# ScalarE's silu for every silu, decays two states at a time, and products of neighbouring states added on GpSimd

**Profile.** How to read it: one execution, slowest core, us unless ns; L and a number is a source line. 1 busy time by engine, 2 the same in 40 slices (tenths; PEclk the granted TensorE clock), 3 DMA queues, 4 the chain that set the end, 5 groups by cost and what they waited for, 6 DMA issues and landing times. The chain is left out here.

```text
span 1196.0 us, 14723 instructions
## 1 busy us (share of the span) xinstructions
PE 936.4 (78%) x4488; PEld 593.2 (50%) x4488; DVE 868.8 (73%) x1265; ACT 533.7 (45%) x1159; POOL 579.9 (48%) x449
## 2 busy tenths in 40 slices
PE   3467667887987999799979897999889878767714
PEld 1022233566555655565646654665556556666501
DVE  2286988888889689969897889888997984333210
ACT  1534534535553546454554555465536433422301
POOL 1164557345664367545664556456744672231041
PEclk9678889999999999899989999999999999998956
DMA  4110113446444445443444435345444463464400
GB/s 117 36 62 36 54 45 129 138 162 204 140 146 155 141 135 191 146 158 126 162 165 162 161 135 188 133 153 181 143 158 155 163 202 124 142 214 152 126 29 9
DMA packets 81536, 160.72 MB, mean 134 GB/s; under 512 B 12337, under 2 KB 55442, under 8 KB 81458
## 3 DMA queue, kind: packets, MB, share of 16 engines
q1 hardware_dynamic: 77362, 151.38, 38.2%
q0 software_dynamic: 4096, 8.40, 2.2%
HBM read 143.35 MB, written 16.38 MB: 134 GB/s over the span
## 5 line engine op out<-in xcount | busy, mean ns | idle before, releaser
L556 POOL TENSOR_TENSOR hc<-h,c_rows 128x1024 f32<-128x1024 f32 x128 | 306.6, 2395 | 310.2 <-DVE h L1002 263.6
L1002 DVE TENSOR_TENSOR_SCAN h<-decay,carry,bank 128x512 f32<-128x512 f32 x256 | 327.5, 1279 | 25.6 <-ACT decay L586 0.9
L827 PE MATMUL bank<-hc,ident 128*128 128x512 f32 x512 | 266.8, 647 | 0.0
L994 DVE TENSOR_TENSOR bank<-dx,bank 128x512 f32<-128x512 f32 x256 | 177.2, 692 | 48.9 <-PE bank L771 40.7
L790 PEld LDWEIGHTS bank<-xsT,w_tile 128*128 128x128 f32 x960 | 130.1, 206 | 117.6 <-issue 108.3
L790 PE MATMUL bank<-xsT,w_tile 128*128 128x128 f32 x960 | 144.7, 298 | 51.7 <-DVE th_gate L1011 38.7
L586 ACT ACTIVATE decay<-delta,a_neg 128x512 f32<-128x512 f32 x256 | 169.4, 713 | 0.4 <-DVE delta L1183 0.3
L1011 DVE SCALAR_TENSOR_TENSOR th_gate<-th_gate,bank 128x512 f32<-128x512 f32 x120 | 81.2, 676 | 107.2 <-ACT th_gate L617 106.3
L617 ACT ACTIVATE th_gate<-bank 128x512 f32<-128x512 f32 x120 | 71.5, 596 | 179.3 <-PE bank L790 178.9
L827 PEld LDWEIGHTS bank<-hc,ident 128*128 128x128 f32 x512 | 105.0, 206 | 82.9 <-issue 76.7
L801 PE MATMUL bank<-xsT,w_tile 128*128 128x128 f32 x960 | 134.5, 286 | 0.0
(11 more groups left out here) (157 smaller groups left out, 1066.5 us busy)
## 6 DMA issues: line engine op xcount, KB each, us to landing
w_tile<-in_L_attn_experts SPq DMA_DIRECT2D x120, 768.0 KB, 4.4
c_rows<-c_dram SPq DMA_DIRECT2D x64, 512.0 KB, 5.1
xs<-xs_dram SPq DMA_DIRECT2D x120, 64.0 KB, 3.9
ys_dram<-ys SPq DMA_DIRECT2D x120, 64.0 KB, 4.1
x_in<-in_L_attn_hidden_states SPq DMA_DIRECT2D x8, 256.0 KB, 2.9
out<-y_out SPq DMA_DIRECT2D x8, 256.0 KB, 2.4
xs_dram<-h SPq DMA_DIRECT2D x2, 960.0 KB, 6.4
xs_dram<-hn,slot POOLq DMA_INDIRECT x64
```

The lines of the kernel that those rows point to most:

```text
L556: pool.tensor_tensor(out=hc[:, n % 2, :, :], in0=h[:, n % 2, :, :], in1=c_rows[:, m % 2, n % 2 * T:(n % 2 + 1) * T].unsqueeze(1).to_broadc ...
L827: last = pe.matmul(state_bank[half][:, :], ident[:, :], hc[:, n % 2, half, :], start=False, stop=(n == NS - 1))
L994: dve.tensor_tensor(out=u_bank[:, :], in0=dx[q][:, half, :], in1=b_bank[:, :], op=ALU.mult).then_inc(u_ready, 1)
L1002: dve.tensor_tensor_scan(out=h[:, n % 2, half, :], data0=decay[:, n % ND, half, :], data1=u_bank[:, :], initial=carry[q][:, n, half:half + ...
```

**Old kernel.**

| what | value |
|---|---|
| median of three runs | 1194.38 us (1192.89 to 1195.23) |
| the profiled execution: its own time / its span | 1197.71 us / 1196.0 us |
| PE busy | 936.4 us (78%) |
| PEld busy | 593.2 us (50%) |
| DVE busy | 868.8 us (73%) |
| ACT busy | 533.7 us (45%) |
| POOL busy | 579.9 us (48%) |
| DMA | 134 GB/s mean |
| granted TensorE clock | 0.916 |

**Reference program.**

```python
xi, z = split(rmsnorm(x) @ in_proj_w)                    # 256 channels each
xi = silu(causal_conv4(xi) + conv_b)
dbc = xi @ x_proj_w                                      # 64 for delta, 16 for B, 16 for C
delta = softplus(dbc[:64] @ dt_proj_w + dt_proj_b)
h[n] = exp(delta * A[n]) * h[n] + delta * xi * B[n]      # over time, for 16 states n
y = sum_n h[n] * C[n] + D_skip * xi
out = (y * silu(z)) @ out_proj_w
ye = (silu(hs @ Wg[e]) * (hs @ Wu[e])) @ Wd[e]           # expert e, for the tokens that chose it
```

**Change tried.** ScalarE's Silu function takes the place of tanh in stage D, for the convolution and for z. VectorE's products at L1011 and L1165, ScalarE's additions and copies around them (L657, L669, L707) and GpSimd's product at L540 go, and so do the folded factors of one half. ScalarE computes the decays of two states at every fourth unit in place of one at every second. GpSimd, having multiplied the second state of a pair, adds the two products, and TensorE adds each pair by one matmul for each half, in units of their own. The buffer for scanned states grows from two to three, that for products from two to four. The order inside the units of TensorE changes, and the split of B and C into bfloat16 parts needs one copy less.

```diff
+NHB = 3
+NC_BUF = 4
...
-    "C_last": 0, "C_gate": 2, "B_init": 3, "C_squares": 5, "C_norm": 6, "C_route": 9, "C_choose": 10, "C_expo": 10, "C_slots": 11,
-    "C_weigh": 12, "C_scatter": 12,
+    "C_last": 0, "C_gate": 2, "B_init": 3, "C_squares": 5, "C_norm": 6, "C_route": 9, "C_choose": 10, "C_expo": 13, "C_slots": 11,
+    "C_weigh": 14, "C_scatter": 12,
...
-        h = sb("h", [P, 2, NH, T])
+        h = sb("h", [P, NHB, NH, T])
...
-        hc = sb("hc", [P, 2, NH, T])
+        hc = sb("hc", [P, NC_BUF, NH, T])
...
-                wait(pool, added, s.count("B", NS, n - 1))
-                pool.tensor_tensor(out=hc[:, n % 2, :, :], in0=h[:, n % 2, :, :],
+                if n % 2 == 1:
+                    wait(pool, added, s.count("B", NS // 2, m - 1))
+                total = s.count("B", NS, n)
+                pool.tensor_tensor(out=hc[:, total % NC_BUF, :, :], in0=h[:, total % NHB, :, :],
                                    in1=c_rows[:, m % 2, n % 2 * T:(n % 2 + 1) * T].unsqueeze(1).to_broadcast([P, NH, T]),
                                    op=ALU.mult).then_inc(hc_ready, 1)
+                if n % 2 == 1:
+                    pool.wait_ge(hc_ready, total + 1)
+                    pool.tensor_tensor(out=hc[:, total % NC_BUF, :, :], in0=hc[:, total % NC_BUF, :, :],
+                                       in1=hc[:, (total - 1) % NC_BUF, :, :], op=ALU.add).then_inc(paired, 1)
...
-                    act.activation(th_gate[:, i % 2, :], g_bank[:, :], ACT.Tanh, scale=0.5).then_inc(th_gate_ready, 1)
+                    act.activation(silu_gate[:, i % 2, :], g_bank[:, :], ACT.Silu).then_inc(silu_ready, 1)
...
-                        act.wait_ge(misc_filled, s.misc(f"A_xi{half}") + 1)
-                        act.activation(conv[:, half, :], misc[:, :], ACT.Identity,
-                                       bias=b_conv[:, half:half + 1]).then_inc(conv_ready, 1)
-                        take(f"A_xi{half}", s, th_conv[:, half, :], misc[:, :], func=ACT.Tanh, scale=0.5,
-                             bias=half_b[:, half:half + 1])
+                        take(f"A_xi{half}", s, act_x[:, half, :], misc[:, :], func=ACT.Silu,
+                             bias=b_conv[:, half:half + 1])
...
-                        take(f"A_z{half}", s, gate_z[q][:, half, :], misc[:, :])
...
-                        act.activation(th_z[:, half, :], gate_z[q][:, half, :], ACT.Tanh, scale=0.5).then_inc(th_z_ready, 1)
+                        take(f"A_z{half}", s, gate_z[q][:, half, :], misc[:, :], func=ACT.Silu)
...
-                    n = k // 2 + 2
-                    if k % 2 == 1 and s.has("B") and n < NS:
-                        decays(s, "B", n)
-                    if k % 2 == 1 and s.has("A") and n >= NS:
-                        decays(s, "A", n - NS)
+                    if k % 4 == 1:
+                        for n in (k // 2 + 2, k // 2 + 3):
+                            if s.has("B") and n < NS:
+                                decays(s, "B", n)
+                            if s.has("A") and n >= NS:
+                                decays(s, "A", n - NS)
...
-            def add_state(s, stage, n):
-
-                pe.wait_ge(hc_ready, s.count(stage, NS, n + 1))
-                for half in range(NH):
-                    last = pe.matmul(state_bank[half][:, :], ident[:, :], hc[:, n % 2, half, :], start=False,
-                                     stop=(n == NS - 1))
-                last.then_inc(added, 1)
+            def add_pair(s, k, half):
+
+                if s.has("C") and k == WHEN["C_last"] + 1:
+                    stage, m = "C", NS // 2 - 1
+                elif s.has("B") and k > 3 and k % 4 == (1, 3)[half]:
+                    stage, m = "B", (k - 5 - 2 * half) // 4
+                else:
+                    return
+                pe.wait_ge(paired, s.count(stage, NS // 2, m + 1))
+                add = pe.matmul(state_bank[half][:, :], ident[:, :], hc[:, s.count(stage, NS, 2 * m + 1) % NC_BUF, half, :],
+                                start=False, stop=(m == NS // 2 - 1))
+                if half == NH - 1:
+                    add.then_inc(added, 1)
 
             def iteration(s):
                 for k in range(UNITS):
+                    if s.has("B") and k == WHEN["B_init"]:
+                        start_states(s)
+                    for half in range(NH):
+                        add_pair(s, k, half)
...
-                        if k % 2 == 1 and k < UNITS - 1:
-                            spread_b(s, "B", (k + 1) // 2)
...
+                    if s.has("B") and k % 2 == 0 and k < UNITS - 2:
+                        spread_b(s, "B", k // 2 + 1)
...
                     if half == 0:
-                        wait(dve, carried, s.count("B", NS, n - 1))
-                        wait(dve, hc_ready, s.count("B", NS, n - 1))
...
+                        wait(dve, carried, s.count("B", NS, n + 1 - NHB))
+                        wait(dve, hc_ready, s.count("B", NS, n + 1 - NHB))
...
-            def tile_silu(s, stage, g):
-
-                i = tile_at(g, 1)
-                if i is not None:
-                    dve.wait_ge(th_gate_ready, s.count(stage, NT, i + 1))
-                    dve.scalar_tensor_tensor(out=th_gate[:, i % 2, :], in0=th_gate[:, i % 2, :], scalar=1.0,
-                                             in1=g_bank[:, :], op0=ALU.add, op1=ALU.mult).then_inc(silu_ready, 1)
...
-                if k == WHEN["A_silu"]:
-                    for half in range(NH):
...
-                        dve.scalar_tensor_tensor(out=act_x[:, half, :], in0=th_conv[:, half, :], scalar=1.0,
-                                                 in1=conv[:, half, :], op0=ALU.add, op1=ALU.mult).then_inc(act_x_ready, 1)
```

More of the change, by code:

```diff
@@ L65 @@
 WHEN = {
-    "C_last": 0, "C_gate": 2, "B_init": 3, "C_squares": 5, "C_norm": 6, "C_route": 9, "C_choose": 10, "C_expo": 10, "C_slots": 11,
-    "C_weigh": 12, "C_scatter": 12,
+    "C_last": 0, "C_gate": 2, "B_init": 3, "C_squares": 5, "C_norm": 6, "C_route": 9, "C_choose": 10, "C_expo": 13, "C_slots": 11,
+    "C_weigh": 14, "C_scatter": 12,
     "E_gather": 22, "E_combine": 28,
-    "F_act": 8, "F_norm": 21,
-    "A_load": 7, "A_squares": 10, "A_norm": 11, "A_silu": 18, "A_one": 19, "A_gate": 20,
+    "F_act": 9, "F_norm": 21,
+    "A_load": 7, "A_squares": 10, "A_norm": 11,
     "A_split": 24, "A_soft": 25, "A_delta": 27, "A_dx": 27, "C_store": 28, "C_rows": 29,
@@ L135, in build @@
         b_conv = sb("b_conv", [P, NH])
-        half_b = sb("half_b", [P, NH])
         w_x = sb("w_x", [P, NH, R + 2 * NS])
@@ L177, in build @@
         halo = [sb(f"halo{q}", [P, NTAP - 1]) for q in range(2)]
-        conv = work[:, 0:NH, :]
-        th_conv = work[:, NH:, :]
-        th_z = sb("th_z", [P, NH, T])
+        bc_parts = sb("bc_parts", [3 * 2 * NS, 2, T])
         act_x = sb("act_x", [P, NH, T])
@@ L184, in build @@
         bc = [sb(f"bc{q}", [3 * 2 * NS, T], BF16) for q in range(2)]
-        bc_full = th_z[0:3 * 2 * NS, 0, :]
-        bc_rest = th_z[0:3 * 2 * NS, 1, :]
-        bc_mid = sb("bc_mid", [3 * 2 * NS, T], BF16)
+        bc_full = bc_parts[:, 0, :]
+        bc_rest = bc_parts[:, 1, :]
         bc_rest2 = tokens[0:3 * 2 * NS, :, :].rearrange("p j d -> p (j d)")
@@ L237, in build @@
         xsT = sb("xsT", [P, 2, P])
-        th_gate = sb("th_gate", [P, 2, FFN])
+        silu_gate = sb("silu_gate", [P, 2, FFN])
         hid = sb("hid", [P, 2, FFN])
@@ L275, in build @@
         ss1_ready, ms1_ready, rstd1_ready, xn_ready = sem("ss1_ready"), sem("ms1_ready"), sem("rstd1_ready"), sem("xn_ready")
-        halo_ready, halo_saved, conv_ready, act_x_ready = (
-            sem("halo_ready"), sem("halo_saved"), sem("conv_ready"), sem("act_x_ready"))
+        halo_ready, halo_saved = sem("halo_ready"), sem("halo_saved")
         centred, centred2, w_in_scaled = sem("centred"), sem("centred2"), sem("w_in_scaled")
-        th_z_ready, th_one_ready, gate_z_ready = sem("th_z_ready"), sem("th_one_ready"), sem("gate_z_ready")
         rest_ready, mid_ready, rest2_ready, bc_ready = sem("rest_ready"), sem("mid_ready"), sem("rest2_ready"), sem("bc_ready")
@@ L285, in build @@
             sem("carried"), sem("added"))
+        paired = sem("paired")
         y_ready, ss2_ready, ms2_ready, rstd2_ready, hn_ready, acc_init = (
@@ L300, in build @@
             sem("x_turned"), sem("xT_taken"), sem("y_filled"), sem("y_taken"), sem("gate_filled"), sem("up_filled"))
-        th_gate_ready, silu_ready, hid_ready = sem("th_gate_ready"), sem("silu_ready"), sem("hid_ready")
+        silu_ready, hid_ready = sem("silu_ready"), sem("hid_ready")
         stats_ready, mv_ready, var_ready, rstd_ready, x1_ready, h_act = (
@@ L535, in iteration @@
                         normalize(s, "F", y_out, mv2, rstd_b, rstd_b_ready, y_out, centred2, y_out_ready)
[L536 to L541, removed]
                     if s.has("A") and k == WHEN["A_dx"]:
@@ L600, in keep_carry @@
```

(78 more changed lines are left out.)

**Forecast.** VectorE and TensorE, each 85% busy, were taken to bound the kernel together; 1194 us less 109 us of VectorE's work plus 25 us of new waits gave 1110 us, between 1060 and 1170.

**After the run.** Change in run time: +6.2%.

The changed kernel takes 1270.89 us (median of four runs, 1264.30 to 1273.75) where the kernel before took 1194.81 us beside it: a ratio of 1.0619, with a 95% interval of 1.0560 to 1.0677. It is slower by 76 us.

What follows compares the result with a forecast made beforehand.

Steps and rivals of the forecast that it cites:

- 109 us of VectorE's work: VectorE loses the 120 expert products, 81 us, and 16 convolution products, 28 us; together 109 us off the time.
- 25 us of waits: Allowance for table loads and decays holding up silus and copies on ScalarE: 25 us of new VectorE and TensorE waits.
- The decays run units ahead of their scan, so most loads should fall into its idle time: On ScalarE, 64 pairs of decays cost 164 us of table loads, mostly hidden because decays are computed early.
- hold ScalarE for 4.1 us, behind which silus and copies queue: In ScalarE's queue, four decays of 0.714 us and a table load take 4.1 us, delaying silus and copies.
- 1194 - 109 + 25: Whole kernel: the former time less VectorE's saved work plus new waits of VectorE and TensorE gives 1110 us.
- The prediction's way to the other side: All 164 us of loads lie in the loop of gate matmul, silu and product: 1249 us; slower had chance 0.15.
- 154 were forecast: GpSimd gains 64 additions, estimated at the 2.4 us of its products, 154 us.
- the 133 forecast: TensorE loses half of its adding matmuls, about 133 us of 266.8.

**Why the prediction was wrong.**

The prediction was 1110 us, between 1060 and 1170, faster with a chance of 0.83; the kernel takes 1271 us. It took 109 us of VectorE's work off the time, let most of ScalarE's table loads fall into ScalarE's idle time, and added 25 us of waits for what is left of them.

**The main cause is ScalarE's queue, in which table loads and pairs of decays stand in front of the silu and the copies that every expert tile needs.** Silu has another table than the decays' exponential, so the trace has 132 loads of 1.283 us in place of 30. With Tanh in Silu's place and nothing else altered, the loads fell to 30 and the time to 1199 us: the loads cost 72 us, 0.7 us for each of the 102. With the decays one state at a time instead of two in a row, Silu kept, the time fell to 1227 us although the loads rose to 236: the pairs cost 44 us. (VectorE's waits for silu alone do not show these 44 us: from 210 to 1008 us their sum rose from 107.9 to 162.9 us, while the wait put down to the up matmul, 44.9 us with pairs, left the list.) With both undone it was 1175 us, 96 us less than the changed kernel. A third and smaller cause is TensorE's order: with the additions and the rows of B back behind the transpose the changed kernel took 1251 us, 20 us less.

**The step that failed** is "The decays run units ahead of their scan, so most loads should fall into its idle time", with the 25 us put for the rest: loads and pairs cost 96 us. The first half was right: the trace names no decay among what the scans waited for. But ScalarE works in order, and the question was not when the decay is needed but what queues behind it. The prediction named that queue ("hold ScalarE for 4.1 us, behind which silus and copies queue") and made it too short and too cheap. In the trace of the changed kernel one such stretch runs from 632.48 to 642.14 us, 9.7 us with three loads, four decays and the softplus, and VectorE waits 8.09 us behind it; over the stretch from 210 to 1008 us the wait for silu alone, for its tanh before, grew from 36.6 to 107.9 us. ScalarE's share of 50% said nothing of this: from 633 to 643 us ScalarE was busy for 9.81 of 10 us. The page of the Trainium skill "ScalarE: Activation LUTs", section "Table sets: the hidden batching unit", says to batch activations by table set rather than by function. The pairing does that, 132 loads instead of 236, and here the time goes the other way by 44 us: the measurement decides.

**The second step that failed** is the sum itself, "1194 - 109 + 25": it credits all of VectorE's saved work to the time, and has no term for TensorE's new order. VectorE did lose 105 us of work. But with loads, pairs and TensorE's order all undone, and VectorE's shorter work kept, the kernel took 1156 us: 40 us were gained, not 109. Of the reason the traces show this much: VectorE and TensorE, each busy for 85% before, take turns by way of ScalarE, in the order product, down matmul, copy, transpose, copy, gate matmul, silu, product. In that run, from 210 to 1008 us, VectorE waits 57 us for the up matmul and 54 us for the row of B, where the kernel before had waits of 36.6 us for tanh and 22.3 us for the row of B as its longest. What exactly holds the remaining 70 us was not separated and stays open; GpSimd's additions and TensorE's lower clock are in that run too.

**The prediction's way to the other side was nearer, and too low.** It gave 1249 us if all 164 us of loads lay in the loop of gate matmul, silu and product. The loop was the right one, but that the sum came near is luck: it took full loads and full gain, where the loads cost 72 us (102 more of them, 131 us long, not 164) and 40 us of the gain are there, and it had neither the pairs nor TensorE's order.

**What held.** GpSimd's additions took 151 us (154 were forecast) and are no net loss against TensorE's: with TensorE adding both products instead, the kernel took 1288 us, 17 us more. TensorE's adding matmuls fell from 266.8 to 159.6 us, 107 us instead of the 133 forecast, since one now takes 716 ns on average and not 647.

**TensorE's clock is not the main cause.** It fell from a mean of 0.916 to 0.845, and the trace shows it at 0.51 behind a stretch in which TensorE had waited for ScalarE. But with loads, pairs and order undone it was 0.853, hardly higher, and the kernel took 1156 us; with the order alone undone it was 0.829, lower still, and the time was 20 us shorter. What the lower clock costs by itself was not separated.

**What to carry to other kernels.**

Before giving a busy in-order engine a new function, list what stands behind each instruction in its queue and who waits for that: an engine that is idle half of the time can still be late at the one place that counts, and batching work that isn't urgent lengthens the wait of what is. Saved work on one of two engines that take turns at 85% each may be worth only a part of its length: here 40 of 109 us came, net of all else that stayed changed. And the order of an engine's work in a unit is part of a change: additions and rows of B put ahead of the transpose cost 20 us here, although VectorE's wait for the row was 44 us shorter that way, since the transpose has ScalarE's copy, the gate matmul, silu and the product behind it.

**What the runs showed of the hardware.**

A switch of ScalarE's table took 1.31 us from the end of one activation to the start of the next, of which the load is 1.28: the load at 632.48 us followed an activation that ended at 632.46, and the first decay started at 633.77. The page of the Trainium skill "ScalarE: Activation LUTs", section "What ACT_TABLE_LOAD costs", gives 1283 ns for the load, which agrees, and about 1380 ns of drain on top, 2.66 us for a switch; no such second part shows in this trace, and the measurement decides.

TensorE's clock fell behind a single long stretch of ScalarE: busy for 2.98 of 10 us from 633 to 643 us, TensorE then had a mean granted clock of 0.51 from 643 to 649 us, near its level of 1.2 GHz, and the eight gate matmul instructions of a tile took 2.05 us instead of 1.13. So here a wait for another engine was paid for a second time by the matmuls behind it.
